# Cross-attention with exact softmax maxima: the maxima turned in blocks before their store, and one sweep more ahead

## The edit

`negmax` is widened to 32 columns, of which 8 hold maxima and the rest stay zero. VectorE transposes it in blocks of 32 by 32 into `negmax_turned` (two buffers), in which each partition holds 32 queries of one column. The store reads that tile, so its pieces are 128 bytes each (128 of them) where they were single values of 4 bytes (1024 of them); the loaded part of `maxima` keeps its order and size. `EXTRA` goes from 3 to 4, so the first four runs have three sweeps each and each phase's last sweep comes in the second run of the phase before it, where it came in the third. TensorE gets the third sweep of the fourth run of phase 0, VectorE's `join_max` moves accordingly, and in phase 0 ScalarE's two `seed_scores` move behind the `k_hi` copies. The wait of `spread_max` is now for the transposition; the place of `spread_max` in the SyncE queue is unchanged.

```diff
--- before.py
+++ after.py
@@ -19,7 +19,8 @@
 RUNS = KT // 2
 SWEEPS = 2 * QT
 FIRST = SWEEPS
-EXTRA = 3
+EXTRA = 4
+BLOCK = 32
 GROUPS = PHASES // 2
 SCALE = float(DH) ** -0.5
 EPS = 1e-5
@@ -133,7 +134,8 @@
         probs = [sb(f"probs{s}", [P, 2, LQ]) for s in range(4)]
         ksum = [sb(f"ksum{s}", [P, 2, LQ]) for s in range(2)]
         piece = [sb(f"piece{s}", [P, 2, 2, QT]) for s in range(2)]
-        negmax = sb("negmax", [P, 2 * QT], F32R)
+        negmax = sb("negmax", [P, BLOCK], F32R)
+        negmax_turned = [sb(f"negmax_turned{s}", [P, BLOCK]) for s in range(2)]
         negmax_wide = sb("negmax_wide", [P, P])
         negrow = sb("negrow", [P, QT, P], F32R)
         mask = sb("mask", [P, QT, P])
@@ -185,6 +187,7 @@
         qk_hi, qk_lo = sem("qk_hi"), sem("qk_lo")
         v_kept = sem("v_kept")
         sweep_done, piece_done = sem("sweep_done"), sem("piece_done")
+        neg_turned = sem("neg_turned")
         neg_done, negrow_done = sem("neg_done"), sem("negrow_done")
         max_stored, seed_in, seeded = sem("max_stored"), sem("seed_in"), sem("seeded")
         st_done, exp_done = sem("st_done"), sem("exp_done")
@@ -218,7 +221,7 @@
                 "sweep": lambda: (piece_done, n + 1),
             }[kind]()
 
-        maxima = [nc.dram_tensor(f"maxima{i}", (2 * QT * P,), F32, kind="Internal").ap() for i in range(2)]
+        maxima = [nc.dram_tensor(f"maxima{i}", (BLOCK * P,), F32, kind="Internal").ap() for i in range(2)]
 
         block = stack.enter_context(nc.Block())
 
@@ -253,12 +256,12 @@
                 return eng.dma_start(tile[:, :], src.rearrange("(a n) -> a n", a=1).broadcast_to([P, D]))
 
             def spread_max(n):
-                eng.wait_ge(neg_done, n + 1)
-                eng.dma_start(maxima[n % 2].rearrange("(h t p) -> p h t", h=2, t=QT),
-                              negmax[:, :].bitcast(F32), allow_slow_non_contiguous=True).then_inc(max_stored, 16)
+                eng.wait_ge(neg_turned, n + 1)
+                eng.dma_start(maxima[n % 2].rearrange("(j b q) -> b j q", j=BLOCK, b=P // BLOCK),
+                              negmax_turned[n % 2][:, :]).then_inc(max_stored, 16)
                 eng.wait_ge(max_stored, 16 * (n + 1))
                 eng.dma_start(seed[n % 2][:, :, :].rearrange("p h q -> p (h q)"),
-                              maxima[n % 2].rearrange("(a n) -> a n", a=1).broadcast_to([P, 2 * LQ])) \
+                              maxima[n % 2][0:2 * LQ].rearrange("(a n) -> a n", a=1).broadcast_to([P, 2 * LQ])) \
                     .then_inc(seed_in, 16)
 
             load_wqk(0)
@@ -639,6 +642,8 @@
                 run(n, 3)
                 for kt in range(4, KT):
                     times_v(KT * n + kt)
+                for s in sweeps_of(RUNS * n + 3)[2:]:
+                    sweep(s)
             project_out(LAST - 1, 0)
             project_out(LAST - 1, 1)
             denominators(LAST)
@@ -735,14 +740,19 @@
                     k_hi(1, 1)
                 if prepares(n):
                     q_hi(n + 2)
-                seed_scores(c + 2)
+                if n:
+                    seed_scores(c + 2)
                 if prepares(n):
                     k_hi(n + 2, 0)
                 if turns_second(n):
                     turn_hi(1, 2 * (n - 1))
-                seed_scores(c + 3)
+                if n:
+                    seed_scores(c + 3)
                 if prepares(n):
                     k_hi(n + 2, 1)
+                if n == 0:
+                    seed_scores(2)
+                    seed_scores(3)
                 exps(c + 2)
                 exps(c + 3)
                 seed_scores(c + 4)
@@ -774,6 +784,7 @@
         def _(eng):
             nc.vector.memset(ones[:, :], 1.0).then_inc(ones_set, 1)
             nc.vector.memset(negmax_wide[:, :], 0.0).then_inc(neg_zero, 1)
+            nc.vector.memset(negmax[:, :].bitcast(F32), 0.0).then_inc(neg_zero, 1)
             nc.vector.memset(ones_r[:, :].bitcast(F32), 1.0).then_inc(ones_set, 1)
 
             def turn_lo(b, g):
@@ -809,17 +820,23 @@
 
             def join_max(n):
                 eng.wait_ge(piece_done, SWEEPS * (n + 1))
-                if n:
-                    eng.wait_ge(max_stored, 16 * n)
-                nc.vector.tensor_reduce(negmax[:, :].rearrange("p (h c) -> p h c", h=2),
+                if n == 0:
+                    eng.wait_ge(neg_zero, 2)
+                else:
+                    eng.wait_ge(neg_turned, n)
+                nc.vector.tensor_reduce(negmax[:, 0:2 * QT].rearrange("p (h c) -> p h c", h=2),
                                         piece[n % 2][:, :, :, :].rearrange("p f h t -> p h t f"),
                                         AX.X, ALU.min).then_inc(neg_done, 1)
 
+            def turn_max(n):
+                eng.wait_ge(neg_done, n + 1)
+                if n >= 2:
+                    eng.wait_ge(max_stored, 16 * (n - 1))
+                nc.vector.transpose(negmax_turned[n % 2][:, :], negmax[:, :].bitcast(F32)).then_inc(neg_turned, 1)
+
             def widen_max():
-                eng.wait_ge(neg_done, 1)
-                eng.wait_ge(neg_zero, 1)
                 nc.vector.tensor_copy(negmax_wide[:, :].rearrange("p (h c) -> p h c", h=2)[:, :, 0:QT],
-                                      negmax[:, :].bitcast(F32).rearrange("p (h c) -> p h c", h=2)) \
+                                      negmax[:, 0:2 * QT].bitcast(F32).rearrange("p (h c) -> p h c", h=2)) \
                     .then_inc(wide_done, 1)
 
             def mask_max(n):
@@ -900,6 +917,7 @@
             for s in range(2, FIRST):
                 pieces(s)
             join_max(0)
+            turn_max(0)
             widen_max()
             q_lo(1)
             mask_max(0)
@@ -933,14 +951,14 @@
                 if PAIRS + 3 <= n < PAIRS + 3 + QT:
                     centre(n - PAIRS - 3)
                     scale_rows(n - PAIRS - 3)
-                for i in s[1][2:] + s[2][:1]:
-                    pieces(i)
                 if n + 1 < PHASES and n:
                     join_max(n + 1)
-                for i in s[2][1:2]:
+                    turn_max(n + 1)
+                for i in s[1][2:] + s[2][:2]:
                     pieces(i)
                 if n == 0:
                     join_max(1)
+                    turn_max(1)
                 adds(4, 1)
                 if n:
                     reciprocals(n - 1, 0)
```

## What the kernel has to compute

```python
qh = (q @ W_qs).reshape(B, Lq, 16, 64)
kh = (k @ W_ks).reshape(B, Lk, 16, 64)
vh = (v @ W_vs).reshape(B, Lk, 16, 64)
attn = softmax(einsum('bqhd,bkhd->bhqk', qh, kh) / 8, axis=-1)
out = einsum('bhqk,bkhd->bqhd', attn, vh).reshape(B, Lq, 1024) @ fc_w + fc_b
x = out + q
return (x - mean(x)) * rsqrt(var(x) + 1e-5) * ln_g + ln_b
```

## Where the time went without the edit

| quantity | before |
|---|---|
| median of 3 executions | 595.37 us (595.03 to 597.52) |
| the profiled execution's own time | 597.76 us |
| its span | 595.8 us |
| mean granted TensorE clock | 0.887 |
| TensorE matmul busy | 470.0 us (79%) |
| GpSimd busy | 365.6 us (61%) |
| ScalarE busy | 323.7 us (54%) |
| VectorE busy | 303.3 us (51%) |
| chain that ended last: store of the maxima | 24% |
| chain that ended last: load of `seed` | 14% |

### Its profile

The page is one execution under the profiler, slowest core; times in us unless marked ns, Lnnn a source line. Parts: engine busy times, 40 slices in busy tenths (PEclk is TensorE's granted clock), DMA queues, the critical chain, the costliest instruction groups (busy, mean ns, idle before and its releaser), DMA issues.

```text
span 595.8 us, 6745 instructions
## 1 busy us (share of the span) xinstructions
PE 470.0 (79%) x2517; PEld 286.6 (48%) x2517; DVE 303.3 (51%) x346; ACT 323.7 (54%) x397; POOL 365.6 (61%) x250
## 2 busy tenths in 40 slices
PE   6968599797969779696969969696987969684862
PEld 4644255563635456463535546353555546342431
DVE  3835346354644636354553625364673837471367
ACT  3243385664747466474737557373746647373730
POOL 5216547595766838684766837686685847585134
PEclk9987989798999979797998979798897979887686
DMA  5420200202020110202030010202011010101011
GB/s 176 142 70 1 52 3 5 68 9 54 10 70 0 24 40 10 72 9 54 1 79 2 11 53 10 70 10 54 0 33 48 11 36 10 36 9 35 10 44 35
DMA packets 34175, 21.85 MB, mean 37 GB/s; under 512 B 18016, under 2 KB 31200, under 8 KB 34144
## 3 DMA queue, kind: packets, MB, share of 16 engines
q1 hardware_dynamic: 33856, 20.39, 13.2%
q10 hardware_dynamic: 288, 1.05, 0.6%
HBM read 20.32 MB, written 1.11 MB: 36 GB/s over the span
## 4 chain that ended last, share of the span: by engine, by line
DMA 39%; PE 26%; POOL 14%; ACT 7%; issue 6%; DVE 6%; SPq 1%; POOLq 0%; ACTq 0%; DVEq 0%
DMA maxima<-negmax 24%; DMA seed<-maxima 14%; PE st L533 10%; PE single L457 8%; POOL ksum L346 7%; ACT st L711 3%; POOL o_lo L356 3%; PE pair L501 3%; ACT probs L701 2%; PE heads L546 2%; DVE piece L807 2%; POOL wo_lo L329 2%; PE pair L457 1%; DMA wqk_raw<-in_L_xattn_W_ks 1%; ACT q_hi L662 1%
## 5 line engine op out<-in xcount | busy, mean ns | idle before, releaser
L346 POOL TENSOR_TENSOR ksum<-ksum,probs 128x1024 f32<-128x1024 f32 x90 | 213.7, 2374 | 75.1 <-ACT probs L701 68.0
L807 DVE TENSOR_REDUCE piece<-pair 128x2 f32<-128x1024 f32 x120 | 147.1, 1226 | 197.3 <-PE pair L501 197.3
L711 ACT ACTIVATE st<-seed 128x1024 f32<-128x1024 f32 x126 | 126.5, 1026 | 112.5 <-DMA seed<-maxima 112.5
L701 ACT ACTIVATE probs<-st 128x1024 f32<-128x1024 f32 x128 | 126.2, 1023 | 69.0 <-PE st L533 69.0
L533 PE MATMUL st<-q_hi,k_hi 64*128 64x512 f32 x256 | 62.6, 478 | 83.3 <-ACT st L711 83.2
L546 PE MATMUL heads<-probs,v 128*64 128x512 f32 x512 | 119.8, 610 | 0.0
L346 POOL TENSOR_TENSOR ksum<-probs 128x1024 f32<-128x1024 f32 x15 | 35.9, 2393 | 70.9 <-ACT probs L701 70.9
L501 PE MATMUL pair<-k_hi,q_hi 64*128 64x512 f32 x240 | 63.0, 516 | 16.3 <-DVE piece L807 6.5
L533 PEld LDWEIGHTS st<-q_hi,k_hi 64*128 64x128 f32 x256 | 29.4, 217 | 94.6 <-issue 85.6
L546 PEld LDWEIGHTS heads<-probs,v 128*64 128x64 f32 x512 | 34.5, 139 | 66.1 <-issue 61.2
L533 PE MATMUL st<-q_lo,k_hi 64*128 64x512 f32 x256 | 59.9, 454 | 0.0
(11 more groups left out here) (130 smaller groups left out, 669.5 us busy)
## 6 DMA issues: line engine op xcount, KB each, us to landing
seed<-maxima SPq DMA_DIRECT2D x16, 512.0 KB, 5.5
wqk_raw<-in_L_xattn_W_qs SPq DMA_DIRECT2D x16, 128.0 KB, 5.2
wqk_raw<-in_L_xattn_W_ks SPq DMA_DIRECT2D x16, 128.0 KB, 5.4
wv_raw<-in_L_xattn_W_vs SPq DMA_DIRECT2D x8, 256.0 KB, 6.1
wo_raw<-in_L_xattn_fc_w SPq DMA_DIRECT2D x16, 128.0 KB, 2.2
ctx_raw<-in_ctx SPq DMA_DIRECT2D x3, 512.0 KB, 6.7
y<-in_x ACTq DMA_DIRECT2D x1, 512.0 KB, 3.8
ctx_raw<-in_ctx ACTq DMA_DIRECT2D x1, 512.0 KB, 5.8
```

Of the source, the lines that this page charges most:

```text
L346: eng.tensor_tensor(ksum[n % 2][:, :, :], left[:, :, :], probs[c % 4][:, :, :], ALU.add).then_inc(ksum_done, 1)
L701: nc.scalar.activation(probs[c % 4][:, :, :], st[c % 2][:, :].rearrange("p (h q) -> p h q", h=2), ACT.Exp).then_inc(exp_done, 1)
L711: nc.scalar.activation(st[c % 2][:, :].rearrange("p (h q) -> p h q", h=2), seed[n % 2][:, :, :], ACT.Copy).then_inc(seeded, 1)
L807: nc.vector.tensor_reduce(piece[n % 2][:, half, :, qt], sweep_banks(s)[:, :].rearrange("p (h k) -> p h k", h=2), AX.X, ALU.max, negate=Tru ...
```

## Timing with the edit

The edit saved 18.2% of the run time.

The kernel after the change takes 488.26 us (484.26 to 488.52), against 595.39 us before in the same comparison: a ratio of 0.8181, 95% interval 0.8158 to 0.8204, 107 us less. The profiled execution has a span of 486.9 us.

A forecast was written before the change was run, and what follows sets the result against it. The round trip of the maxima bounds each phase before the change, TensorE after it. 595 us less TensorE's 83 us wait behind the seed copies gives 512 us, with smaller effects left to cancel; range 494 to 538 us.

The forecast's parts named there:

- this first term: TensorE's wait behind the seed copies, 83 us in all, was to go, taking 595 us to 512 us.
- two smaller terms: Per phase: a possible clock gain up to 1.8 us, against GpSimd and ScalarE waits of a microsecond or two; assumed to cancel.
- new waits of GpSimd and ScalarE: In some phases, GpSimd and the order of ScalarE's work were to add a microsecond or two of waiting.
- the clock term: After TensorE's idle spell, the granted clock of 0.91 may rise, worth up to 1.8 us a phase.

## Afterwards

### Why the time fell by more than predicted

**The main cause.** Before the change each phase waits for a round trip of the maxima: they are stored to DRAM and loaded back as the seed, and from the first use of that seed a leg of work leads to the split of the output weights, behind which the next store is issued. The store was 1024 values of 4 bytes and took 8.6 us of the trip; as 128 pieces of 128 bytes it takes 2.1 us. With the transposed store alone, and the sweeps in the old order, the kernel took 485.8 us (0.8151 of before, 0.8123 to 0.8179), as fast as with the whole change (488.3 us, 0.8181). With the earlier sweeps alone it took 587.5 us (0.985). When the short store was made four times in a row, 7.8 us of round trip, one execution took 545.3 us: 57 of the 107 us were back. The other 50 us agree in size with an estimate from that trace: the load of the seed and the leg stayed shorter than before, by 1.5 and by 0.7 to 2.0 us a phase, and the four stores by 0.8, together 45 to 65 us in 15 phases. So the length of the round trip is the cause.

The Trainium skill, "DMA: Bandwidth & Descriptors", section "Rules for kernel authors", says that a DMA with a non-contiguous last dimension becomes one descriptor for each element. This trace agrees: 34175 packets before and 19648 after are 908 less for each of 16 stores, where the pieces are 896 less.

**What was right.** The prediction said that the round trip bounds each phase; that the store's time goes by its pieces, with 2.0 to 2.8 us estimated and 2.1 us measured; that the earlier sweeps matter little, since the store waits in the SyncE queue behind the weight load (in one phase the turned maxima are ready at 161.9 us and the store goes out at 167.5); and that TensorE becomes the bound. Its sum was therefore 595 us less TensorE's wait behind the seed copies, 83 us: 512 us. That wait fell from 83.2 to 5.3 us. All of TensorE's idle time fell from 125.8 us (a span of 595.8 less 470.0 busy) to 44.4 (486.9 less 442.5), by 81.4 us, so this first term was right.

**The step that failed.** The prediction had two smaller terms, the clock that may rise when the idle spell goes, up to 1.8 us a phase, and new waits of GpSimd and ScalarE of a microsecond or two, and let them cancel without a reason. They did not. The clock rose from 0.887 to 0.966, and TensorE's busy time, for the same 2517 matmuls, fell by 27.5 us (470.0 to 442.5), which is 1.8 us for each of 15 phases. The new waits hardly exist: TensorE's idle time apart from the seed copies is 39.1 us where it was 42.6, and a phase of 26.4 us holds 26.28 us of matmul. Of the 24 us between the predicted 512 and the measured 488, the clock term makes 27.5; against it stand 1.6 us that the idle time fell short of 83, and 1.8 us by which the two profiled spans differ more than the two median times.

In the trace before, the clock is lost where TensorE waits. In one phase it waits 6.13 us for the seed copy, to 211.56 us; the granted clock falls within that wait, is 0.50 (1.2 GHz) from 210 to 214 us, where TensorE is at work again, and is back at 1.00 (2.4 GHz) from 216 us on. After the change the same phase is at 1.00 throughout. The Trainium skill, "TensorE: Matmul & The Clock Gate", Part 1, "What's actually happening", says that the throttled clock is the default and that activity releases it; the granted clock of 0.90 in that phase, with 6.35 us of idle time, and of 1.00 after, with 0.12 us, agrees.

That the time now reached is TensorE's own work at full clock, and not something else that the change brought, was shown from the other side. The kernel before, with the slow store, was given 6.87 us of extra matmuls a phase in the spell where TensorE waits. Its clock rose to 0.971, and it took 593.6 us, of which 15 x 6.87 = 103 us were that extra work. Less it, a phase is 26.6 us and the whole 490.6 us, within 1% of the kernel after.

**A step that came out right by luck.** The prediction let the round trip close in 28.4 us (19.6 for the leg, 0.4 for the issue of the weight load, 2.4 for the store, 6.0 for the load of the seed) and called this less than TensorE needs, without a number for that need. TensorE needs 26.4 us, so with 28.4 the round trip would have stayed the bound, at 2 us a phase more. It did not: ScalarE, which waited 112.5 us for the seed before, waits 1.3 us after. Two terms of the trip had shrunk as well. The leg was 19.6 us with slow matmuls in it; in a phase at a clock of 1.00, with the short store made four times, it was 17.6. The load of the seed takes 4.0 us behind the short store. So the trip would need 17.6 + 0.4 + 2.1 + 4.0 = 24.1 us, an estimate from those rows, about 2 us under TensorE's 26.4. The leg's part of this rests on one phase. Both terms were taken from a trace in which the thing to be removed was still at work.

**What stays open.** It is not known how much a full clock alone would be worth with the slow store. With about 3.4 us of extra matmuls a phase, too little to fill the wait, on a chip where the kernel before took 611.7 us, the clock rose from about 0.88 to 0.93 and the ratio was 0.983 (0.974 to 0.992), so part of the lost clock was on the round trip.

### What to carry to other kernels

When a wait that idles TensorE in every period goes, look for two gains: the idle time itself (here 81 us), and the slow matmuls that follow the idle spells in the trace (here 27 us); price TensorE's work from a stretch at a clock of 1.00, not from its busy time beside the waits. Read the clock of each stretch first, since not every spell costs it: with the short store made four times, a phase with 3.25 us of idle time kept a clock of 1.00. Reprice the terms of a chain the same way before comparing it with the new bound, and put a number on that bound. Count the pieces of a small transfer on a serial path: here 16 KB in 128 pieces, three quarters of them zeros, took 2.1 us and 4 KB in 1024 pieces 8.6 us. Turn the data on an engine that has time (here 0.21 us) and store rows.

### What the runs showed that was not expected

The load of the seed, and the weight loads queued behind it, are faster behind a store of 128-byte pieces than behind one of single values, although each is issued only after the store has landed. The seed's median was 5.5, 5.4 and 5.4 us in three kernels with single values (before, earlier sweeps alone, extra matmuls) and 4.0, 3.9 and 4.1 us in three with 128-byte pieces (after, transposition alone, four stores); the weight loads for the keys took 5.4 us before and 4.2 after. The four short stores took nearly as long as the old one, 7.8 us against 8.6, and the load behind them was fast all the same, so a longer pause between the transfers does not explain it. What does was not tried.
